# Eight points and four rows instead of six points and two rows in the column filtering of the first layer, with the row differences on GpSimd

### What is the reference?

```python
def qkv(w1x1, b1x1, w3, w5):
    t = _conv(x, w1x1, b1x1)
    return jnp.concatenate([_conv(t, w3, pad=1, groups=groups), _conv(t, w5, pad=2, groups=groups)], axis=1)
...
attn_s = jax.nn.softmax(jnp.einsum('bhcn,bhdn->bhcd', q_s, k_s) * temp_s[None], axis=-1)
out_s = jnp.einsum('bhcd,bhdn->bhcn', attn_s, v_s).reshape(b, c, h, w)
out_s_l = jnp.concatenate([_conv(x, c3_w, pad=1, groups=groups), _conv(x, c5_w, pad=2, groups=groups)], axis=1)
ssa = _conv(jnp.concatenate([out_s, out_s_l], axis=1), projs_w)
return fsa + ssa
```

### What does the change do?

The 5x5 filters now use eight points for four rows of output instead of six points for two, and the 3x3 filters use six of the same eight points. A group of eight rows is one 5x5 unit of two tiles of four rows, and in the q/k stretch one 3x3 unit beside it; a matmul still covers 256 columns. The points come in pairs, one pair in each PSUM bank; ScalarE copies the second of a pair out of PSUM, scaled, and VectorE forms sum and difference (pair), joins pairs (join_pairs) and makes the four rows (rows_of_unit). Each pair has one bank, where the units had two sets of banks before. The differences of rows two apart, which the points start from, are computed by GpSimd one group ahead. The extra matmuls for the image's last row go; the bias at the image's edge is added by VectorE in the first and last group. The folded weights have 40 taps instead of 30, and those for c are loaded after the q/k stretch.

```diff
-NP = 6
-T3W, T5W = 3 * NP, 5 * NP
+NP = 8
+T3W, T5W = 3 * 6, 5 * NP
+TVW = 5 * 6
...
-        SLOT = {1: (0, 0), 3: (0, 1), 2: (1, 0), 4: (1, 1), 0: (2, 0), 5: (2, 1)}
+        FIVE = ((0, (1, 2)), (1, (3, 4)), (2, (6, 7)), (3, (0, 5)))
+        THREE = ((4, (1, 2)), (5, (3, 4)), (3, (6, 7)))
...
+                def form(c, at0, j, ready, read, n_read, of_=usual, between=None, n_steps=None):
...
+                    two_rows = lambda v_: v_.rearrange("p (t n) -> p t n", t=2)[:, :, 0:2 * WP]
+                    s_from = lambda k_: two_rows(of_.steps[:, k_ * WP:(k_ + 8) * WP])
+                    steps = of_.steps[:, 0:10 * WP]
+                    pts = {k_: of_.pts[:, r, :, e, :] for k_, (r, e) in POINT.items()}
+                    first, second, third = of_.of
+                    low_, high_ = (lambda v_: v_[:, :, 0:WP]), (lambda v_: v_[:, :, WP:2 * WP])
+                    ends = of_.pts[:, 3].rearrange("p t e w -> p t (e w)")
+                    if n_steps is None:
+                        inc(V.tensor_tensor(steps, xrows(2, 10), xrows(0, 10), ALU.subtract))
+                    else:
+                        dve.wait_ge(s_sp.sem, s_sp.at(b, n_steps))
                     dve.wait_ge(read.sem, read.at(b, n_read))
...
+                    dve.wait_ge(c.sem, c.at(b, at0[0]))
+                    inc(V.tensor_tensor(first, s_from(3), s_from(1), ALU.subtract))
+                    inc(V.scalar_tensor_tensor(second, s_from(3), 4.0, s_from(1), ALU.mult, ALU.subtract))
                     wait(1)
...
+                    inc(V.scalar_tensor_tensor(first, two_rows(xrows(3, 8)), -2.25, first, ALU.mult, ALU.add))
+                    inc(V.scalar_tensor_tensor(third, s_from(1), -4.0, s_from(3), ALU.mult, ALU.add))
+                    wait(2)
+                    inc(V.scalar_tensor_tensor(pts[3], high_(second), 0.5, low_(second), ALU.mult, ALU.add))
+                    inc(V.scalar_tensor_tensor(pts[4], high_(second), 0.5, low_(second), ALU.mult, ALU.subtract))
+                    wait(3)
+                    inc(V.tensor_tensor(pts[1], high_(first), low_(first), ALU.add))
                     if between:
                         between()
+                    inc(V.tensor_tensor(ends, s_from(0), s_from(4), ALU.add))
+                    inc(V.tensor_tensor(pts[2], high_(first), low_(first), ALU.subtract))
                     wait(1)
...
+                    inc(V.scalar_tensor_tensor(ends, s_from(2), 4.25, ends, ALU.mult, ALU.subtract))
+                    inc(V.scalar_tensor_tensor(pts[6], low_(third), 0.5, high_(third), ALU.mult, ALU.add))
+                    V.scalar_tensor_tensor(pts[7], low_(third), -0.5, high_(third), ALU.mult, ALU.add).then_inc(ready.sem, 1)
                 def low(high, low_, ready, j, buf, of_=usual):
                     dve.wait_ge(ready.sem, ready.at(b, j + 1))
                     dve.wait_ge(high.sem, high.at(b, j + 1))
...
+                    V.scalar_tensor_tensor(VPF[buf][:, 1], of_.flat, XSCALE, VPF[buf][:, 0], ALU.mult, ALU.subtract).then_inc(low_.sem, 1)
+                def pair(i, bank, copied, n_copied, read):
+                    dve.wait_ge(copied.sem, copied.at(b, n_copied))
+                    plus = bk[bank][:, 0:256]
+                    v_ = pair_sums[i]
+                    V.tensor_tensor(v_[:, 0:256], plus, minus[i][:, 0], ALU.add)
+                    if i == 0:
+                        V.tensor_tensor(v_[:, 256:512], plus, minus[i][:, 0], ALU.subtract).then_inc(read.sem, 1)
+                    else:
+                        V.scalar_tensor_tensor(v_[:, 256:512], plus, (2.0, 0.5)[i - 1], minus[i][:, 1], ALU.mult, ALU.add).then_inc(read.sem, 1)
+                def join_pairs(c, at0, read, n_read):
+                    dve.wait_ge(read.sem, read.at(b, n_read))
+                    V.scalar_tensor_tensor(upper, pair_sums[1], 4.0, pair_sums[0], ALU.mult, ALU.add).then_inc(c.sem, 1)
+                    V.tensor_tensor(pair_sums[0], pair_sums[0], pair_sums[1], ALU.add).then_inc(c.sem, 1)
+                    at0[0] = at0[0] + 2
+                def rows_of_unit(c, at0, q, read, n_read):
+                    dve.wait_ge(read.sem, read.at(b, n_read))
                     dve.wait_ge(c.sem, c.at(b, at0[0]))
...
+                    V.tensor_tensor(q[:, 0:512], pair_sums[2], pair_sums[0], ALU.add).then_inc(c.sem, 1)
                     at0[0] = at0[0] + 1
+                    return V.scalar_tensor_tensor(q[:, 512:1024], pair_sums[2], 0.25, upper, ALU.mult, ALU.add)
...
+                def five(j, at0, between):
+                    q = qa[0]
+                    dve.wait_ge(vq.sem, vq.at(b, at0[0]))
+                    dve.wait_ge(s_y.sem, s_y.at(b, j * 2))
+                    pair(0, 0, s_cp, j * 6 + 1, s_bd)
+                    pair(1, 1, s_cp, j * 6 + 2, s_bd)
+                    join_pairs(vq, at0, s_bd, j * 6 + 2)
+                    between()
+                    pair(2, 2, s_cp, j * 6 + 3, s_bd)
+                    dve.wait_ge(s_sq.sem, s_sq.at(b, j * 4 - 2))
+                    dve.wait_ge(s_fl.sem, s_fl.at(b, j * 4 - 2))
+                    rows_of_unit(vq, at0, q, s_bd, j * 6 + 3).then_inc(vq.sem, 1)
+                    at0[0] = at0[0] + 1
+                    dve.wait_ge(vq.sem, vq.at(b, at0[0]))
+                    dve.wait_ge(s_un.sem, s_un.at(b, j * BANKS + 4))
+                    ends = by_row(q)[:, 0:4:3, :]
+                    m = V.tensor_tensor(ends, bk[3][:, :].rearrange("p (k n) -> p k n", k=2), ends, ALU.add)
...
+                    m.then_inc(s_y.sem, 1)
...
+                def three(j, at0):
...
+                    dve.wait_ge(s_y.sem, s_y.at(b, j * 2 + 1))
+                    pair(0, 4, s_cp, j * 6 + 4, s_bd)
+                    pair(1, 5, s_cp, j * 6 + 5, s_bd)
+                    join_pairs(vq, at0, s_bd, j * 6 + 5)
+                    pair(2, 3, s_cp, j * 6 + 6, s_bd)
+                    dve.wait_ge(s_sq.sem, s_sq.at(b, j * 4))
+                    dve.wait_ge(s_fl.sem, s_fl.at(b, j * 4))
+                    m = rows_of_unit(vq, at0, q, s_bd, j * 6 + 6)
...
+                    m.then_inc(s_y.sem, 1)
...
                 def body(j, par):
...
+                    at0 = [j * QK_STEP + EARLY_FORM]
                     if not is_last(j):
...
+                        form(vq, at0, j + 1, s_pq, s_lq, j + 1, n_steps=j + 1)
+                    five(j, at0, (lambda: None) if is_last(j) else (lambda: low(s_hq, s_lq, s_pq, j + 1, 1 - par)))
+                    three(j, at0)
...
                 def body(j, par):
                     at0 = [j * OUT_STEP + FORM]
                     if not is_last(j):
...
+                        form(vf, at0, j + 1, s_pf, s_lf, j + 1, n_steps=j + NJ + 1)
+                    dve.wait_ge(vf.sem, vf.at(b, at0[0]))
+                    pair(0, 0, s_co, j * 3 + 1, s_fd)
+                    pair(1, 1, s_co, j * 3 + 2, s_fd)
+                    join_pairs(vf, at0, s_fd, j * 4 + 2)
+                    if not is_last(j):
+                        low(s_hf, s_lf, s_pf, j + 1, 1 - par)
+                    pair(2, 2, s_co, j * 3 + 3, s_fd)
+                    rows_of_unit(vf, at0, x1sum, s_fd, j * 4 + 3).then_inc(vf.sem, 1)
+                    at0[0] = at0[0] + 1
                     if more and is_first(j):
                         norm_rows(b + 1)
...
+                    dve.wait_ge(vf.sem, vf.at(b, at0[0]))
+                    dve.wait_ge(s_ob.sem, s_ob.at(b, j * 4 + 4))
+                    V.tensor_tensor(x1sum, banks[:, 3:5, :].rearrange("p k n -> p (k n)"), x1sum, ALU.add).then_inc(s_fd.sem, 1)
+                    for i in range(2):
+                        dve.wait_ge(sxc[i], b * (8 * NK) + j * 16 + 16)
+                        dve.wait_ge(s_x1st[i], b * (8 * NK) + j * 16 + 16)
+                    dve.wait_ge(s_bn.sem, s_bn.at(b, j * 2))
+                    dve.wait_ge(s_fd.sem, s_fd.at(b, j * 4 + 4))
+                    for i in range(2):
+                        V.scalar_tensor_tensor(x1c[i].rearrange("p (i w) -> p i w", i=4), by_row(x1sum)[:, :, i * P:(i + 1) * P], col(26), xch[i].rearrange("p (i w) -> p i w", i=4), ALU.mult, ALU.add).then_inc(s_x1.sem, 1)
+                    dve.wait_ge(s_x1.sem, s_x1.at(b, j * 2 + 2))
+                    for i in range(2):
+                        V.bn_stats(stats[:, bass.ds(j * 2 + i, 1), :], x1c[i]).then_inc(s_bn.sem, 1)
...
+            def point(bank, half, k_, weights, nb, V_, off, fresh):
+                o = bk[bank][:, half * 256:half * 256 + 256].rearrange("p (t w) -> p t w", t=2)
+                r, e = POINT[k_]
                 for n_ in range(nb):
                     for wh, ph in ((0, 0), (0, 1), (1, 0)):
...
+                        m = mm(o, weights[:, wh, n_, :], V_[:, ph, r, :, e, off + n_:off + n_ + P], start=(fresh and n_ == 0 and wh == 0 and ph == 0), stop=(n_ == nb - 1 and wh == 1))
                 return m
...
+                def bank_of(bank, ks, weights_of, nb, V_, off, bias):
```

(170 more changed lines are left out.)

451 lines of the change are left out of this document (188 added, 263 removed).

### Where does the old version spend its time?

How to read it: one execution, slowest core, us unless ns; L and a number is a source line. 1 busy time by engine, 2 the same in 40 slices (tenths; PEclk the granted TensorE clock), 3 DMA queues, 4 the chain that set the end, 5 groups by cost and what they waited for, 6 DMA issues and landing times.

```text
span 24493.7 us, 342082 instructions
## 1 busy us (share of the span) xinstructions
PE 22048.4 (90%) x113121; PEld 13058.4 (53%) x113121; DVE 20111.8 (82%) x24473; ACT 13210.3 (54%) x18815; POOL 12339.5 (50%) x4613
## 2 busy tenths in 40 slices
PE   5999999898999999998888888888888888898898
PEld 4777777787878777773333333333333333333333
DVE  4666667576666666669999999999999999999999
ACT  2223141423232232317777777777777777777776
POOL 0000000000000000009999999999999999999998
PEclk8999999999999999999999999999999999999999
DMA  3032222314040312224444444444444444444444
GB/s 113 31 95 69 83 82 58 107 39 126 23 130 19 102 57 84 67 62 183 168 191 166 169 191 165 169 191 166 169 191 165 194 167 165 193 167 164 194 167 163
DMA packets 1134983, 3189.40 MB, mean 130 GB/s; under 512 B 345641, under 2 KB 617402, under 8 KB 848954
## 3 DMA queue, kind: packets, MB, share of 16 engines
q1 hardware_dynamic: 1134394, 3181.84, 35.5%
HBM read 2885.04 MB, written 296.49 MB: 130 GB/s over the span
## 4 chain that ended last, share of the span: by engine, by line
PE 34%; DVE 9%; issue 6%; ACT 4%; DMA 2%; DVEq 0%; ACTq 0%; POOL 0%; SPq 0%; POOLq 0%
PE yp L2161 17%; PE pj L2117 8%; DVE hid L2384 4%; DVE hid L2390 3%; PE pj L2146 2%; PE pj L2176 2%; PE pj L2134 2%; PE pj L2125 2%; PE yp L2153 2%; ACT t L2243 1%; DMA img<-x 1%; DMA bc<-bc_rows 1%; DVE delta L2426 1%; ACT xn L2257 1%; ACT du L2291 1%
## 5 line engine op out<-in xcount | busy, mean ns | idle before, releaser
L2492 POOL TENSOR_TENSOR hid<-hid,bc 128x2048 f32<-128x2048 f32 x2048 | 7814.5, 3816 | 909.8 <-DVE carry L2398 907.0
L2161 PE MATMUL yp<-hid,ident 128*128 128x512 f32 x16384 | 7346.9, 597 | 430.6 <-POOL hid L2492 430.3
L2466 POOL TENSOR_SCALAR_AFFINE_SELECT ident<-ident 128x128 f32<-128x128 f32 x1 | 0.3, 294 | 10985.5 <-DVE ident L2351 10985.5
L2161 PEld LDWEIGHTS yp<-hid,ident 128*128 128x128 f32 x16384 | 3040.5, 189 | 4630.6 <-issue 3959.2
L2384 DVE TENSOR_TENSOR_SCAN hid<-da,carry,t 128x512 f32<-128x512 f32 x3968 | 4857.9, 1266 | 111.0 <-DVE carry L2398 8.9
L2390 DVE TENSOR_TENSOR_SCAN hid<-t,carry,hid 128x512 f32<-128x512 f32 x3968 | 4828.1, 1258 | 30.2 <-ACT t L2232 29.4
L2485 POOL TENSOR_TENSOR hid<-bc,du 128x1024 f32<-128x1024 f32 x2048 | 4101.5, 2003 | 197.2 <-PE yp L2161 171.1
L2232 ACT ACTIVATE t<-delta,v_a 128x512 f32<-128x512 f32 x4096 | 2660.1, 681 | 1573.3 <-DVE hid L2390 1570.3
L1291 PE MATMUL bk<-region 128*128 128x256 f16 (+2 forms) x30640 | 3377.7, 266 | 36.9 <-ACT region L1657 19.2
L2117 PE MATMUL pj<-xn,w_x 128*128 128x512 f32 x4096 | 2377.1, 734 | 1077.2 <-ACT xn L2257 1029.3
L1291 PE MATMUL bk<-work,region 128*128 128x256 f16 x27336 | 3138.9, 272 | 99.2 <-DVE work L996 75.6
(11 more groups left out here) (299 smaller groups left out, 22376.9 us busy)
## 6 DMA issues: line engine op xcount, KB each, us to landing
bc<-bc_rows SPq DMA_DIRECT2D x1024, 2048.0 KB, 7.1
work<-in_shift_d SPq DMA_DIRECT2D x256, 512.0 KB, 4.5
work<-in_x SPq DMA_DIRECT2D x256, 256.0 KB, 2.9
work<-in_x SPq DMA_DIRECT2D x128, 512.0 KB, 5.2
xpad<-in_x SPq DMA_DIRECT2D x32, 2048.0 KB, 12.5
gated<-work SPq DMA_DIRECT2D x256, 256.0 KB, 2.4
region<-gated SPq DMA_DIRECT2D x256, 256.0 KB, 2.7
region<-heads SPq DMA_DIRECT2D x1024, 64.0 KB, 2.2
```

Source lines behind the costliest of these rows:

```text
L2161: m = nc.tensor.matmul(yp[:, h, :], ident[:, :], hid[:, k % 4, n, :], start=False, stop=(g == G - 1 and n == 3), skip_group_check=True)
L2492: nc.gpsimd.tensor_tensor(hid[:, k % 4, :, :], hid[:, k % 4, :, :], bc[:, g, 1, :, :], ALU.mult).then_inc(s_hc.sem, 1)
```

### How long did it take before?

| | us |
|---|---|
| median of 3 runs | 24516.0 (24512.64 to 24519.95) |
| span of the profiled execution | 24493.7 |
| PE, DVE, ACT, POOL busy in it | 22048.4, 20111.8, 13210.3, 12339.5 |
| the first layer, by the POOL row of the slices below | up to about 18 of 40 slices |

### Did it help?

The edit saved 6.0% of the run time.

The changed kernel takes 23,052.3 us (median of 4 runs, 23,047.1 to 23,053.6) against 24,516.3 us of the kernel before: ratio 0.9403, 95% interval 0.9389 to 0.9416, or 1.46 ms less. The profiled execution spans 23,050.7 us.

The account below looks back on a forecast made before the run. TensorE was taken to bound both stretches, with VectorE the next limit in the output; savings of 0.92 ms in q/k and 0.61 ms in output, less small costs, sum to -1.49 ms: 23,030 us, range 22,880 to 23,330.

Parts of the forecast that it names:

- TensorE paces both stretches, and a q/k group loses 6.9 us to end at 23.5 us: Both rewritten stretches: TensorE sets the pace; 60 matmuls fewer a group save 6.9 us; q/k saves 0.92 ms in all.
- VectorE becomes the limit of the output stretch, at some 19 us a group: Output stretch: VectorE's 18.5 us exceeds TensorE's 16.9, so a group takes some 19 us with small waits, saving 0.61 ms.
- VectorE's operations add up to 18.5 us, by 158 ns and 1.04 ns a column: New output group: 28 VectorE operations over 13,520 columns, each costing about 158 ns plus 1.04 ns a column, make 18.5 us.
- GpSimd's subtraction costs VectorE nothing: Each group: GpSimd's subtraction of 1,320 columns, some 2.6 us, fits the group and does not slow VectorE.
- The evidence for it: 1,210 ns for 1,024 columns in the second layer, beside a busy GpSimd: VectorE's 1,210 ns for 1,024 columns beside a busy GpSimd was taken to show no slowing.
- Tail, taps and setup, +0.04 ms together: Outside the groups: dropping the last-row tail saves about 0.04 ms; ten more taps per image and longer setup cost about 0.08.

### Why was the prediction right in its time, and where its steps were not?

The kernel fell by 6.0%, to 23,052 us where 23,030 were forecast. That the time came out so near is in part luck, as two errors in VectorE's share of the output stretch nearly cancel. The main cause is the matmuls that the eight points save, 60 in each of 128 q/k groups and as many in each output group, in a kernel that TensorE paced in both stretches. With just as many matmuls left out, and the output loads issued in time, the kernel before falls from 24,502 to 23,376 us, which is 1.13 of the 1.46 ms.

- *TensorE paces both stretches, and a q/k group loses 6.9 us to end at 23.5 us.* Right. It measured 31.0 us before and 24.0 us after, with TensorE busy 460.00 of 460 us before and 300.00 of 300 us after: 7.0 us x 128 = 0.90 ms against the 0.92 forecast. In the output stretch TensorE was busy 368.00 of 370 us before.
- *VectorE becomes the limit of the output stretch, at some 19 us a group.* The outcome is right: 18.6 us, 5.4 us x 128 = 0.69 ms against 0.61. Twelve more matmuls in a group cost 0.17 us of their 1.4, so TensorE no longer paces it. But its operations would leave it level with TensorE; what puts it behind is a wait for GpSimd, as the next two steps show.
- *VectorE's operations add up to 18.5 us, by 158 ns and 1.04 ns a column.* This term was 1.3 us too large. The rows give durations, and operations overlap: those of 0.42 us start 0.33 us apart. With GpSimd's subtraction cut to 4 columns, and the other differences left out, the same VectorE operations took 17.2 us a group in the middle of the stretch, waiting for nothing but their own results. TensorE, forecast at 16.9 us, was busy 200.00 of 200 us in that kernel, so without the wait for GpSimd the two engines are level; which of them would pace the stretch then, no run shows.
- *GpSimd's subtraction costs VectorE nothing.* This step failed, and hid the error of the one above. In all but the last output groups of an image, the first VectorE operation with both inputs in SBUF that follows GpSimd's start, the one that joins the first two pairs, takes 2.45 us instead of 0.69, until GpSimd's 2.98 us are over. With GpSimd cut to 4 columns it took 0.69 us and the kernel 0.20 ms less; with the subtraction back on VectorE it took 0.69 us as well. The 1.3 us too much in the sum and the 1.76 us of waiting left out of it nearly cancel: 17.2 and 1.76 make the 18.95 us that a group takes in the middle of the stretch (18.6 on average). That is luck. The rule behind it stands in the Trainium skill, "SBUF — State Buffer", section "Who interferes with whom": a VectorE instruction with two SBUF inputs contends with a GpSimd instruction that reads SBUF, and one with at most one SBUF input, outside the two-port modes, does not. The trace agrees on both sides: 2.45 us against 0.69, and the pairs that read PSUM stay at 0.42 us.
- *The evidence for it: 1,210 ns for 1,024 columns in the second layer, beside a busy GpSimd.* The row was read rightly and was of the wrong kind. That operation multiplies t, which the second layer holds in PSUM (`t0 = pb("t0", [P, 2, CH])`, a PSUM tensor), by du from SBUF: one SBUF input, where the join has two.
- *The loads of the output stretch, which the forecast left out.* VectorE need not be the next limit below TensorE. In the kernel before it is not: with 60 matmuls fewer in each group and nothing else changed, its output group stayed at 24.5 us, as the queue issues the loads for a half group behind a store that waits for VectorE's last result, and TensorE then waited some 60 us in 300 for loads. With the loads ahead of the store the group fell to 20.2 us, and the kernel from 23,915 to 23,376 us. The changed kernel is free of this limit in either order of its queue (23,059 us with the store first), as it needs the loads only after 120 filter matmuls of a group, where the other needs them after 60 of each half group.
- *The rest.* The last 0.33 ms beyond fewer matmuls and timely loads lie in the group times of both stretches: 25.7 to 24.0 us in q/k, 20.2 to 18.6 us in the output, together some 0.4 ms, less what is lost outside. In q/k the kernel before with fewer matmuls had TensorE wait 14.0 us in 350 for ScalarE's copies, about 1 us a group; the changed kernel has no such wait. The offload to GpSimd is part of that: with the differences back on VectorE the q/k group took 24.7 us, as ScalarE's copies then come late for TensorE, and the kernel 0.3% longer; the output group hardly changed (18.5 us), as the offload pays by waiting what it saves in work. The forecast had counted the offload as harmless in q/k, not as a gain.
- *Tail, taps and setup, +0.04 ms together.* Mis-sized. From image to image the kernel before takes (10,544.8 - 2,510.4) / 6 = 1,339.1 us, the changed one (9,165.0 - 2,239.1) / 6 = 1,154.3 us, by the reduction that ends a q/k stretch. That is 184.7 us less, where 16 groups of each kind give 16 x (7.0 + 5.4) = 198; some 14 us an image, 0.11 ms, go back to the parts between. Which of them was not taken apart.

### What carries over to other kernels?

When an engine paces a stretch, work taken from it is paid out only down to the next limit, and that may be none of the engines: look which queue entry waits for what ahead of the loads that the faster engine will need. Before work goes to GpSimd, list VectorE's operations that will run at that time by where their inputs lie; a row of undisturbed VectorE operations counts as evidence only if they have the same number of SBUF inputs. And sum an engine's work by the distance of starts in the time line, not by the durations in the rows.

### What did the runs show of the hardware that was not expected?

- A VectorE operation of 512 columns with both inputs in SBUF took 2.45 us beside GpSimd's subtraction of two SBUF inputs and 0.69 us without it, whereas four operations with one input in PSUM, ahead of it and also beside GpSimd, kept 0.42 us. The wait shows as the operation's own duration, not as idle time ahead of it, so the list of waits doesn't name it.
- GpSimd's subtraction over 1,320 columns took 2.98 us, where 2.00 us for a product over 1,024 columns in the second layer give 2.6; why it is longer is open.
- In the kernel before with 60 matmuls fewer in each group, where TensorE waited for loads in each half group, the granted clock of the output stretch was 0.91 on average, mostly the upper of its two levels (2.4 GHz) and in part the lower (1.2 GHz), and 1.00 in the changed kernel, where TensorE was busy 90% of the time.
